# A decoder layer's last steps: which expert batches stand ahead of the second routing

### What does this kernel compute?

```python
def _L0_attn_ref(x, Wq, Wk, Wv):                 # 16 heads of 8 channels
    q, k, v = (heads(x @ W.T) for W in (Wq, Wk, Wv))
    ...
    q = q * cos + _rotate_half_interleaved(q) * sin
    k = k * cos + _rotate_half_interleaved(k) * sin
    attn = softmax(einsum('bhnd,bhmd->bhnm', q, k) * scale)
    out = einsum('bhnm,bhmd->bhnd', attn, v)
    ...
def _L0_ffn_ref(hidden_states, router_w, expert_weights):
    ...
    logits = x @ router_w.T
    probs = jax.nn.softmax(logits, axis=-1)
    topk_vals, topk_idx = jax.lax.top_k(probs, K_TOP)
    topk_w = topk_vals / (topk_vals.sum(-1, keepdims=True) + 1e-06)
    expert_out = jnp.einsum('nh,eho->eno', x, expert_weights)
    ...
    out = ((combined + remap_bias) * weights).sum(axis=0)
...
x = x + _L0_attn_ref(_layernorm(x), Wq, Wk, Wv)
x = x + _L0_xattn_ref(_layernorm(x), ctx, ctx, Wq, bq, Wk, bk, Wv, bv, Wo, bo)
x = x + _L0_ffn_ref(_layernorm(x), router_w, expert_weights)
return x
```

### What does the change do?

Only the two tables change. Before, batches 0 and 1 stood in step 31, 2 and 3 in step 32, 4 and 5 in step 33, 6 in step 34 and 7 in step 35, and the second routing was spread over steps 36 to 38 with batches 8, 9, ... from step 39. Now batches 0 and 1 stand at the end of step 32, behind the last weighing, 2, 3 and 4 at the ends of steps 33, 34 and 35, and 5, 6 and 7 behind the whole second routing at the end of step 36; batch 8 follows in step 37. The logits of group 2 move from step 32 to step 34. The work itself stays the same.

```diff
--- before.py
+++ after.py
@@ -71,8 +71,8 @@
     18: (("context_v", 3),),
     19: (("y", 0),),
     20: (("y", 1), ("cross_q", 3)),
-    32: (("y", 13), ("expert", 2)),
-    33: (("y", 14), ("expert", 4)),
+    32: (("y", 13),),
+    33: (("y", 14),),
     34: (("y", 15),),
 } | {t: (("y", t - 19),) for t in range(21, 32)}
 LATE = {
@@ -106,16 +106,14 @@
     28: (("logits", 1), ("route_max", 0)),
     29: (("route_first", 0),),
     30: (("route_second", 0), ("route_gates", 0)),
-    31: (("expert", 0), ("expert", 1)),
-    32: (("logits", 2), ("expert", 3)),
-    33: (("expert", 5),),
-    34: (("expert", 6),),
-    35: (("expert", 7),),
-    36: (("logits", 3), ("route_max", 1)),
-    37: (("route_first", 1),),
-    38: (("route_second", 1), ("route_gates", 1)),
-} | {31 + b: (("expert", b),) for b in range(8, B)}
-FIRST, LAST = -AHEAD, 31 + B - 1
+    32: (("expert", 0), ("expert", 1)),
+    33: (("expert", 2),),
+    34: (("logits", 2), ("expert", 3)),
+    35: (("expert", 4),),
+    36: (("logits", 3), ("route_max", 1), ("route_first", 1), ("route_second", 1), ("route_gates", 1),
+         ("expert", 5), ("expert", 6), ("expert", 7)),
+} | {29 + b: (("expert", b),) for b in range(8, B)}
+FIRST, LAST = -AHEAD, 29 + B - 1
 
 
 SINGLES = {"self_x": "act", "self_v": "act", "expert": "dve"}
```

### Where does the old version spend its time?

How to read it: one execution, slowest core, us unless ns; L and a number is a source line. 1 busy time by engine, 2 the same in 40 slices (tenths; PEclk the granted TensorE clock), 3 DMA queues, 4 the chain that set the end, 5 groups by cost and what they waited for, 6 DMA issues and landing times.

```text
span 229.3 us, 7006 instructions
## 1 busy us (share of the span) xinstructions
PE 185.8 (81%) x2504; PEld 119.0 (52%) x2504; DVE 185.7 (81%) x419; ACT 129.4 (56%) x281; POOL 164.5 (72%) x342
## 2 busy tenths in 40 slices
PE   7685886759989787877977878899998899976890
PEld 2352444536757555655646646577676646441330
DVE  6799649945799989989998998997986886868872
ACT  2205111446777766767776767676776855550762
POOL 7578594975688788878879876776667456870795
PEclk9998899967999999999999999999997999988999
DMA  5663641145423513517425315230000000000011
GB/s 147 175 183 95 184 108 47 35 112 137 123 64 106 139 49 98 142 30 197 111 52 139 97 48 143 55 92 4 4 7 1 3 1 26 23 23 23 18 32 47
DMA packets 23080, 17.86 MB, mean 78 GB/s; under 512 B 3485, under 2 KB 22534, under 8 KB 23046
## 3 DMA queue, kind: packets, MB, share of 16 engines
q1 hardware_dynamic: 22518, 17.15, 28.4%
q10 hardware_dynamic: 528, 0.26, 0.4%
HBM read 3.41 MB, written 1.05 MB: 19 GB/s over the span
## 4 chain that ended last, share of the span: by engine, by line
DVE 37%; PE 29%; issue 14%; POOL 8%; ACT 4%; DMA 2%; SPq 2%; DVEq 0%; POOLq 0%; ACTq 0%
DVE smax L1026 21%; PE ps_pair L538 6%; PE ps_both L600 5%; PE ps_x L634 4%; PE ps_pair L579 3%; PE ps_both L577 3%; DVE rsum L1060 3%; POOL two L1207 2%; DVE xh L901 2%; DVE xh L980 2%; DMA hid<-in_x 2%; POOL one L1209 2%; PE ps_pair L618 2%; SPq L377 2%; POOL hid L1212 1%
## 5 line engine op out<-in xcount | busy, mean ns | idle before, releaser
L1026 DVE TENSOR_REDUCE smax<-ps_both 128x8 f32<-128x1024 f32 x61 | 74.4, 1220 | 14.9 <-PE ps_both L600 13.3
L820 ACT ACTIVATE probs<-ps_pair 128x1024 f32<-128x1024 f32 x64 | 65.5, 1023 | 32.5 <-PE ps_pair L618 32.3
L600 PE MATMUL ps_both<-kst,qst 62*128 62x128 bf16 x488 | 24.9, 221 | 19.1 <-DVE smax L1026 16.3
L634 PE MATMUL ps_x<-probs,vpad 128*32 128x128 f32 x1024 | 36.3, 285 | 0.0
L600 PEld LDWEIGHTS ps_both<-kst,qst 62*128 62x128 bf16 x488 | 15.3, 95 | 34.5 <-DVE smax L1026 24.9
L634 PEld LDWEIGHTS ps_x<-probs,vpad 128*32 128x32 f32 x1024 | 27.3, 113 | 4.2 <-issue 1.0
L618 PE MATMUL ps_pair<-qst,kst 64*128 64x128 bf16 x512 | 26.2, 220 | 1.7 <-ACT probs L820 1.0
L1243 POOL CAST shift<-smax 128x16 bf16<-128x16 f32 x32 | 6.3, 198 | 26.5 <-DVE smax L1026 23.4
L901 DVE TENSOR_SCALAR xh<-hid,moments,rstd 128x128 f32<-128x128 f32 x23 | 20.4, 888 | 1.0 <-POOL rstd L1136 1.0
L538 PE MATMUL ps_pair<-xt,wt 128*128 128x512 f32 x32 | 16.5, 664 | 5.4 <-ACT xt L734 5.4
L1136 POOL TENSOR_TENSOR rstd<-rvar,minus_half 128x1 f32<-128x1 f32 x32 | 18.4, 574 | 2.7
(11 more groups left out here) (143 smaller groups left out, 371.4 us busy)
## 6 DMA issues: line engine op xcount, KB each, us to landing
kst<-part SPq DMA_DIRECT2D x48, 128.0 KB, 2.6
qst<-part SPq DMA_DIRECT2D x48, 128.0 KB, 2.5
qst<-shift_t SPq DMA_DIRECT2D x64, 4.0 KB
out<-hid SPq DMA_DIRECT2D x8, 128.0 KB, 1.8
hid<-in_x SPq DMA_DIRECT2D x1, 768.0 KB, 6.3
experts_s<-in_L_ffn_expert_weights SPq DMA_DIRECT2D x1, 512.0 KB, 4.0
hid<-in_x ACTq DMA_DIRECT2D x1, 256.0 KB, 3.9
constants_s<-in_constants SPq DMA_DIRECT2D x1, 192.0 KB, 3.3
```

The source lines that it names most:

```text
L600: ins = pe.matmul(banks[a][:, N * p:N * p + N], qst[rows, ring, GB * half + p, cols], kst[rows, ring, GB * half + p, cols], start=True, st ...
L634: last = pe.matmul(ps_x[32 * j:32 * j + 32, N * a:N * a + N], vpad[u % 2][:, 4 * a + j, 32 * s:32 * s + 32], probs[u % 2][:, j // 2, a, (2 ...
L820: nc.scalar.activation(probs[u % 2][:, half, :, :, :].rearrange("m a p n -> m (a p n)"), ps[:, :, :].rearrange("m k n -> m (k n)"), ACT.Ex ...
L1026: nc.vector.tensor_reduce(smax[u % 2][:, :, GB * half:GB * half + GB], ps_both[:, :, :].rearrange("n a (p m) -> n a p m", p=GB), AX.X, ALU ...
```

### How fast was the old version?

| | |
|---|---|
| median of 3 runs | 232.66 us (231.36 to 233.48) |
| profiled execution, its own time | 231.3 us |
| its span in the profile | 229.3 us |
| granted TensorE clock, mean | 0.962 |
| TensorE / VectorE / ScalarE / GpSimd busy | 81% / 81% / 56% / 72% |

### What happened to the run time?

Change in run time: +1.2%.

The changed kernel takes 234.66 us (median of 11 runs, 233.44 to 236.01); the kernel before, on the same chip, 231.76 us (231.19 to 233.48). The ratio is 1.0119, 95% interval 1.0085 to 1.0153: slower by 1.2%. The profiled execution took 233.56 us, with a span of 231.5 us (before 229.3 us).

The account below looks back on a forecast made before the run. GpSimd was taken to set the end, at 1.76 us per batch behind the second routing. 5.1 us more behind it minus a 3.9 us earlier start made some 1 us slower: 233.6 us, range 231.6 to 236.0.

Parts of the forecast that it names:

- within 1%: Whole kernel: the changed time lies within 1% of the kernel before; chance 0.58.
- slower by over 1%: Whole kernel: the change makes it slower by over 1%; chance 0.33.
- Three batches off the front, 5.2 us: Ahead of the last weighing: batches 0, 1 and 2 removed, about 5.2 us of TensorE time; start near 184.3 us.
- Following the chain through I get 3.9 us: Last attention batch's chain, passing behind batches 0, 1, 2 and 4: second routing starts 3.9 us earlier, near 201.1.
- The routing itself: Second routing on VectorE: starts near 201.1 us and ends near 207.7.
- the sum: Whole kernel: 5.1 us more behind the routing minus 3.9 us earlier start, some 1 us slower.
- 5.1 us more behind the routing: Routing's end to GpSimd's last sum: 19.5 us plus about 1.0 waiting for batch 7, against 15.4 before.
- The way to the other side: Chain freed of interleaved experts gains say 6 us, batch 7 in time: end at about 231.0 us; no separate chance.
- The clock: Tail: granted at 1.00, but could drop after the longer idle time and cost 2 to 3 us more.

Follow-up runs that it names:

- the first experiments: Four follow-up kernels run side by side on one chip, each altering the batch order, GpSimd's sums or TensorE's wait; 234.65, 235.77, 235.34 and 234.59 us, kernel before 231.5 us.

### Why was the prediction right about the way and too small in size?

It was forecast that the kernel becomes slower, because the routing starts earlier by less than the three batches behind it cost. That held; the forecast of 233.6 us from 232.66 was a loss of 0.4%, the measured ratio is 1.0119 (1.0085 to 1.0153), and within 1% had been given more weight than slower by over 1%. The measured time, 234.66 us, lies in the stated range. That 233.6 came within 1.1 us of it is in part luck: the kernel before took 231.76 us in eleven runs, 0.9 less than the 232.66 us in three that the forecast set out from, so the loss was 2.9 us and not 0.9.

**The main cause.** Batches 5, 6 and 7 stood in the chain of the last attention batch, where they filled TensorE's waits, and now stand behind the second routing, where each one lengthens GpSimd's row of sums by 1.76 us. Call the tail what lies between the transposition of attention unit 29's output on TensorE and GpSimd's last sum. Leaving out the expert work of these three batches took 6.1 us from the changed kernel's tail (46.17 to 40.10 us) and 1.5 us from that of the kernel before (43.77 to 42.23); a low clock under the last logits takes some 0.8 us of the latter, without which it would be 2.4. The emptied place ahead of the last weighing gives back only 2.1 us (42.23 to 40.10), 1.3 without that clock. With batches 0 to 4 as before and only 5 to 7 moved behind the routing the kernel took 1.6% more (235.77 against 231.5 us). The timed runs of the two kernels without the batches are less sharp than their traces: once in the other order (medians 231.05 us with the changed tables and 228.74 with those before, of four widely scattered executions each), once in this one (228.39 and 229.13, of six). Nor is the number of batches behind the routing all that counts: with none ahead of the last weighing and all eight ahead of the last logits, so that eight are left behind the routing as before, the kernel was still slower than before (234.65 against 231.5 us). There the chain was the longer one, by 1.5 us of batches that no longer fitted into its waits and by about 3.3 us of low clock in it and behind the routing, half of that an estimate.

**"Three batches off the front, 5.2 us."** The last weighing starts 4.83 us earlier, counted from the transposition of unit 29's output. It had been put near 184.3 us and came at 184.51; TensorE waits on the way for the copy of unit 29's output, which the three batches had hidden:

```profile
183.88 0.41 PE L670 MATMUL ps_y<-constants_s,ot 128*128 128x128 f32 x2 [0.33 <-ACT att_t L850]
```

**"Following the chain through I get 3.9 us."** The routing was to start 3.9 us earlier, as the chain has to pass behind work of the batches that now stand in it. This is the first term that was mis-sized: the routing starts 3.5 us earlier (201.45 against 204.96 us), 3.4 counted from unit 29. Between the last weighing and the last logits there are five batches in both kernels, but it takes 15.63 instead of 14.17 us. TensorE waits there for 0.68 us (VectorE's accumulations of batches 0 and 1 come before unit 31's output), 1.08 us (the bank pair of batch 2's products) and 1.43 us (ScalarE does batch 4's products before it copies the last row):

```profile
190.46 0.33 PE L688 MATMUL ps_y<-constants_s,att 128*128 128x128 f32 x1 [0.68 <-DVE att L1064]
...
193.92 1.03 PE L570 MATMUL ps_pair<-router_t,vself 128*128 128x8 f32 x8 [1.08 <-ACT vself L812]
...
200.14 1.06 PE L570 MATMUL ps_pair<-router_t,vself 128*128 128x8 f32 x8 [1.43 <-ACT vself L812]
```

In the kernel before the waits of the same stage were 0.19, 0.93 and 0.35 us:

```profile
199.09 1.13 PE L579 MATMUL ps_pair<-experts_s,vself 128*128 128x512 f32 x2 [0.19 <-ACT prod L791]
...
202.97 0.33 PE L660 MATMUL ps_x<-constants_s,xh 128*128 128x128 f32 x1 [0.93 <-DVE xh L901]
203.65 1.06 PE L572 MATMUL ps_pair<-router_t,vself 128*128 128x8 f32 x8 [0.35 <-ACT vself L814]
```

The waits add up to 3.19 against 1.47 us. That the engine named in the second one stands for the bank pair is read from the order of the work (the products ended at 193.78 us); in the changed order without batches 5 to 7 the same wait is put down to the products themselves. No run tried another order of these batches.

```profile
194.01 1.03 PE L573 MATMUL ps_pair<-router_t,vself 128*128 128x8 f32 x8 [1.08 <-ACT prod L794]
```

**The routing itself.** Its start near 201.1 us and its end near 207.7 took for granted that it lasts as long as before, 6.6 us. It took 7.12 us, because it now has GpSimd's sums of batch 5 beside it. With those sums held until its end it took 6.34 us. The 6.6 us of the kernel before hold one such delay as well, 0.52 instead of 0.22 us at 205.22 us beside a sum of batch 7. The growth of 0.5 us is the term that the sum lacked.

**"5.1 us more behind the routing."** For the three batches this counted 1.97 + 10 x 1.76 us to the last sum (19.6, where 19.5 was written), and 1.0 us for a wait ahead of batch 7, against 15.4 us before. Measured 20.71 against 15.42 us, 5.29 more: the waits for a bank, the gap of 1.0 us ahead of batch 7 (measured 1.09) and the period of 1.76 us came as forecast. So the sum was 5.3 + 0.5 - 3.4 = 2.4 us in the tail, not 1.

**The way to the other side.** The rival was a chain that gains 6 us, with batch 7 in time and an end near 231.0 us. A gain of 6 us with batch 7 in time did not come: 3.5 us, and a wait of 1.09.

**The clock.** It was taken as granted at 1.00 in the tail, with a fall behind the longer idle time as a risk of 2 to 3 us. In the windows of the kernel before it was 0.66 from 205 to 210 us already, and 1.00 only behind that. In the profiled execution of the changed kernel its low stretch fell into the routing, as before, and cost nothing behind it. In most other executions of the changed kernel the mean granted clock was 0.935 to 0.944 with spans of 232.5 to 233.6 us, in three of eleven 0.957 or 0.958 with 231.4 to 231.8 us. The medians are 2.9 us apart and the two profiled spans 2.2; that the low stretch makes up the rest is likely, but no run settles it. What it costs in such an execution the changed kernel with GpSimd's first sums of batch 5 held shows: at a mean clock of 0.945 it took 1.7 us more in the chain and 2.4 more behind the routing than the profiled execution of the changed kernel. The kernel before has such executions too (spans of 230.4 and 232.1 us at 0.942, in two of seven beside the first experiments). Keeping TensorE busy in its wait for the gates changed nothing (234.59 us, and 46.06 us for the tail).

### What carries over to other kernels?

A piece of filler work has no price of its own, only a price at its place: a batch cost 0.5 to 0.8 us in the half-empty chain of a dependent computation, about 1.7 us (an estimate from one trace) in a chain that was already filled, and 1.8 to 2.0 us in the row behind the last dependency. Before filler is moved to let a chain start sooner, read how much of the chain was waiting anyway: taking three batches (5.2 us of TensorE) out of this one shortened it by 2.0 us. And count what the engines do beside a serial run of small operations, for it can be lengthened from there.

### What did the runs show of the hardware?

GpSimd's sums hold up VectorE's two-input operations. Beside GpSimd's sum of 205.76 to 206.49 us a VectorE operation on two SBUF tensors took 0.73 us and ended at 206.57; beside the next one, 206.56 to 207.02, one took 0.50 and ended at 207.10; with the sums held until the routing's end they took 0.22 us each. The Trainium skill, "SBUF — State Buffer", section "SBUF: two separate sides", says that the port pair which VectorE and GpSimd share is a lock held for a whole instruction, and that a VectorE operation with two SBUF inputs wants it against a GpSimd operation that reads SBUF; the trace agrees, with the ends 0.08 us apart in both cases. Accumulations whose first input lies in PSUM took 0.35 us beside GpSimd's sums, as alone. An operation on a single f32 tensor was held too: in the kernel before, the last batch's normalisation took 0.73 instead of 0.34 us beside GpSimd's sum of 202.11 to 202.83 us, and TensorE's wait of 0.93 us ended on it:

```profile
202.18 0.73 DVE L901 TENSOR_SCALAR xh<-hid,moments,rstd 128x128 f32<-128x128 f32 x1 [1.01 <-POOL rstd L1136]
```

The low stretch of the granted clock lay over the last logits in all three traces in which only two batches were left in the chain: around TensorE's waits of 1.32, 0.71 or 0.72, and 1.86 us the clock fell (near 199.9, 199.9 and 197.3 us), and the last logits took 1.87 or 1.88 instead of 1.06 us. With five batches in the chain it fell only behind them, in the kernel before near 205.1 and in the changed one near 201.5 us. That the waits brought it forward is likely and not shown, as no run filled them with other work. If so, a filler that is taken away can cost a part of what it frees.
